# Four moves in the attention loop of a graph kernel: maxima stored to DRAM, values summed first, a second wait for GpSimd, four PSUM windows

## The chip, the cores and the metric

One Trainium2 chip, of which the program uses one core. The metric is the device time of one execution in microseconds (us); lower is better. The core has TensorE (PE, with its weight loads shown apart as PEld), VectorE (DVE), ScalarE (ACT), GpSimd (POOL) and SyncE (SP), which here only issues DMAs. The engines run their own instruction streams in order and wait for one another through semaphores.

## The reference, cut to what matters

The program computes four graph blocks one after the other on 12500 nodes of 64 features and 212500 edges sorted by their destination. Each block ends in a residual. The first three are sums over edges; the fourth, which the change touches, is an attention over the edges of each destination:

```python
d = gelu(layer_norm(gelu(layer_norm(x @ Wd1 + bd1, g1, b1)) @ Wd2 + bd2, g2, b2))
w1 = features @ W1; w2 = features @ W2; w3 = features @ W3
logits = w1[target] - w2[source] + d
seg_max = segment_max(logits, target)
e = exp(logits - seg_max[target])
denom = segment_sum(e, target)
a = e / denom[target]
out = segment_sum(a * (w3[source] + d), target)
```

## The kernel before, in words

The edges are padded and cut into chunks of 128; 16 chunks are a turn (104 turns), 8 chunks are a group (208 groups). Eight passes go over the edges, one for each aggregation. Passes 0 to 6 gather table rows by an indirect DMA of GpSimd (L650), one chunk at a time, multiply them by one-hot matrices on TensorE and add the result into `agg` on VectorE. The last pass, number 7, is the attention loop, and the change lies wholly in it, but for one instruction in the set-up.

In the attention loop the edges lie along the free axis: the 128 partitions are 64 features times two halves of the edge list (the even chunks of a group are in partitions 0 to 63, the odd ones in 64 to 127), so a group is a tile of 128 x 512. For group c, in buffer half h = c modulo 2:

- SP issues the loads of the group (`attention_loads`, L585 to L604): eight windows of the w1 table (L594), the edge part d (L595, `dt_in`), the destinations of the edges, broadcast over the partitions (L600, `dst_ab`), and two halves of the mask that marks where a destination begins (L603). All twelve count on one semaphore, `in3[h]`. The windows and d wait for `values_ready` of group c-2, the destinations and mask for `shift_ready` and `spread_ready` of group c-2.
- GpSimd gathers eight chunks (128 rows of 128 numbers each; columns 0 to 63 are -w2, columns 64 to 127 are w3) into `gathered`, after ScalarE has copied their indices into `idx` (L925), which ScalarE does when `values_ready` says that the rows of group c-2 have been read.
- TensorE sums the logits in PSUM (`logits`: d by the identity, L1817; eight gathered chunks by the identity, L1823; eight windows of w1 by the one-hot `spread`, L1834) and the values in another PSUM bank (`values`: d again, L1869; the other half of the gathered chunks, L1872). In `logits` the four chunks of one half of the partitions come first, then the four of the other; in `values` the two halves alternate.
- VectorE takes the running maximum with a scan (L1474), builds the shift of the old sums (L1478, L1481) and the excess (L1482); ScalarE takes the two exponentials (L929, L931); VectorE scans the sum of e (L1497), multiplies by the values (L1500) and scans the weighted sum (L1506). In between it builds the next `spread` (L1442) and the matrices `ends` that pick the last edge of each destination (L1451).
- TensorE turns the two sums (`turn_back`, L1848, L1851) and the maxima (`turn_maxima`, L1860) back to edges in rows, ScalarE copies them from PSUM (L911, L913, L917), and TensorE picks the ends (`collect`, L1808), eight products a group, one for each chunk. VectorE adds each to `agg` (L1156). An extra small product beside every second one (L1804) picks the maximum at one special edge, the last of the destination that lies across the two halves of the edge list (`star`).

The work of three groups is interleaved by hand. An iteration c of TensorE is: values(c), turn_back(c-1), logits(c+1), turn_maxima(c-1), with the eight `collect` of group c-2 put between the pieces by `between()`. An iteration of VectorE is group c with the eight additions of group c-2 between its steps, in a fixed order: the addition k waits for the collect k. The products of `collect` go in turn to two PSUM banks, `window3`.

## Time and profile before

| | |
|---|---|
| time of three runs | 16477.82 us median (16471.98 to 16481.75) |
| the profiled execution | 16483.96 us, of which its span is 16481.9 us |
| PE busy over the span | 12520.9 us (76%) |
| DVE busy | 10474.9 us (64%) |
| POOL busy | 11388.8 us (69%) |
| ACT busy | 3016.0 us (18%) |
| mean granted TensorE clock | 0.893 of full speed |

The span runs from the first to the last instruction of the profiled execution. Busy shares are averages over all stages; the attention loop is the last long stage, from about 13893 us, where the first scan of a maximum begins, to about 16385 us, where the last does. An fp32 product of TensorE is recorded as two matmuls, so the counts of those are twice the number of products.

### The profile page before, as it was taken

What the parts mean: (1) busy time and instruction counts of PE and PEld (TensorE: products, weight loads), DVE (VectorE), ACT (ScalarE), POOL (GpSimd) and SP (SyncE); (2) the same over time, 40 slices, a digit from 0 to 9 for tenths busy, and PEclk for the clock granted to TensorE, in tenths of its full rate; (3) what the DMA queues carried; (4) which work ended last, traced back from release to release, by engine and by line L of the source; (5) the groups of instructions that cost most, each with busy time, mean ns of one, the idle gap of its engine ahead of it and who ended that gap; (6) DMA issues with size and microseconds to landing.
All of it is one profiled execution on the core that took longest, in us unless ns stands there. A gap on an engine that the chain in (4) does not pass through costs nothing.

```text
span 16481.9 us, 281541 instructions
## 1 busy us (share of the span) xinstructions
PE 12520.9 (76%) x54826; PEld 6948.6 (42%) x54826; DVE 10474.9 (64%) x32727; ACT 3016.0 (18%) x4249; POOL 11388.8 (69%) x11204
## 2 busy tenths in 40 slices
PE   5666333336988888788888888888566667999998
PEld 3333222223333433444454445334222225777776
DVE  6666333335556555667767775666655556888888
ACT  0000000001000000133323332332222222222222
POOL 5777666666776677467767776777677774777775
PEclk9999999999998899799989997998555556999998
DMA  7811111114664566477767775666111113555564
GB/s 298 337 26 22 9 9 9 9 9 136 187 188 138 173 191 190 108 236 237 235 191 236 240 227 165 197 196 167 34 33 33 33 33 93 153 152 152 152 153 121
DMA packets 1508268, 2269.30 MB, mean 138 GB/s; under 512 B 728651, under 2 KB 932811, under 8 KB 1488940
## 3 DMA queue, kind: packets, MB, share of 16 engines
q1 hardware_dynamic: 1065744, 1740.76, 32.8%
q0 software_dynamic: 417280, 476.00, 14.7%
q10 hardware_dynamic: 24348, 42.84, 0.7%
q8 instruction: 289, 4.73, 0.1%
q14 instruction: 607, 4.97, 0.1%
HBM read 1926.62 MB, written 331.85 MB: 137 GB/s over the span
## 4 chain that ended last, share of the span: by engine, by line
PE 56%; DVE 16%; issue 14%; POOL 6%; DVEq 4%; DMA 4%; ACT 1%; POOLq 0%; SPq 0%; ACTq 0%
PE psum L1651 16%; PE psum L1635 13%; DVE wide L1232 7%; POOL ring L650 5%; PE psum L1808 4%; PE psum L1707 3%; PE psum L1710 3%; PE psum L1714 3%; PE psum L1834 3%; DVE ring L1142 3%; PE psum L1823 2%; DVEq L1159 2%; DVE agg L1156 2%; DMA ring<-table,idx 2%; PE psum L1595 2%
## 5 line engine op out<-in xcount | busy, mean ns | idle before, releaser
L650 POOL DMA_INDIRECT ring<-table,idx x10592 | 10479.0, 989 | 4042.0 <-issue 3052.8
L1635 PE MATMUL psum<-ring 128*64 128x128 f32 (+1 forms) x17856 | 4249.2, 346 | 3058.3 <-issue 1559.7
L1156 DVE TENSOR_TENSOR agg<-psum,agg 64x128 f32 (+1 forms) x10592 | 3000.5, 283 | 3356.9 <-PE psum L1635 2978.7
L1635 PEld LDWEIGHTS psum<-ring 128*64 128x64 f32 (+1 forms) x17856 | 2504.6, 181 | 5536.0 <-issue 4175.2
L1651 PE MATMUL psum<-xn_flat,stage 128*64 128x512 f32 (+3 forms) x8820 | 4066.7, 588 | 7.8 <-DMA xn_flat<-a_d 4.9
L1142 DVE TENSOR_SCALAR ring<-iota,dst_l,weight 128x128 f32<-128x128 f32 x7264 | 2570.1, 355 | 737.6 <-issue 514.6
L1651 PEld LDWEIGHTS psum<-xn_flat,stage 128*64 128x64 f32 (+1 forms) x8820 | 1321.8, 172 | 1347.5 <-issue 1303.0
L722 ACT COPY idx<-src_i 128x16 int32 (+1 forms) x558 | 112.8, 202 | 7098.0 <-PE psum L1635 7041.2
L1232 DVE RECIPROCAL wide<-wide 128x512 f32<-128x512 f32 x416 | 1389.9, 3341 | 0.6
L674 POOL DMA_INDIRECT a_d<-wide x544 | 857.8, 1577 | 536.6 <-DMA a_d<-wide 504.0
L1714 PE MATMUL psum<-hist_hi,stage 128*128 128x98 bf16 x3344 | 798.5, 243 | 408.6 <-DVE hist_hi L1281 395.4
L1312 DVE TENSOR_SCALAR wide<-psum,wide 128x128 f32<-128x128 f32 x544 | 190.4, 350 | 1228.0 <-PE psum L1731 1228.0
L1280 DVE TENSOR_SCALAR stage<-iota_b,hist_f 128x128 bf16<-128x128 bf16 x3344 | 880.9, 263 | 1.4
L1714 PEld LDWEIGHTS psum<-hist_hi,stage 128*128 128x128 bf16 x3344 | 329.7, 100 | 1279.2 <-DVE hist_hi L1281 824.0
L1281 DVE TENSOR_SCALAR hist_hi<-iota_b,hist_f 128x98 bf16<-128x98 bf16 x3344 | 859.2, 257 | 0.0
L804 ACT ACT_TABLE_LOAD x416 | 533.7, 1283 | 1068.9 <-DVE wide L1234 1064.9
L1710 PE MATMUL psum<-wide,blk 128*128 128x512 f32 x832 | 551.1, 749 | 42.3 <-ACT wide L794 36.3
L1707 PE MATMUL psum<-wide,mlp 6*128 6x512 f32 (+1 forms) x832 | 574.7, 778 | 2.9 <-ACT wide L804 1.3
L1142 DVE TENSOR_SCALAR ring<-iota,dst_l 128x128 f32<-128x128 f32 x1664 | 467.7, 281 | 143.5 <-PE psum L1635 134.5
L798 ACT ACT_TABLE_LOAD x415 | 532.4, 1283 | 9.3 <-issue 0.7
L804 ACT ACTIVATE wide<-wide,mlp_b 128x512 f32<-128x512 f32 x416 | 338.2, 813 | 989.1 <-DVE wide L1234 986.6
L1834 PE MATMUL psum<-wide 128*64 128x128 f32 x3328 | 495.6, 283 | 0.0
(249 smaller groups left out, 11880.5 us busy)
## 6 DMA issues: line engine op xcount, KB each, us to landing
xn_flat<-a_d SPq DMA_DIRECT2D x1960, 512.0 KB
a_d<-wide SPq DMA_DIRECT2D x9, 25088.0 KB, 175.7
ring<-table,idx POOLq DMA_INDIRECT x10592
wide<-in_dst_rows SPq DMA_DIRECT2D x208, 512.0 KB
stage<-table SPq DMA_DIRECT2D x490, 128.0 KB
wide<-w_table SPq DMA_DIRECT2D x1664, 32.0 KB
wide<-edge_d SPq DMA_DIRECT2D x208, 256.0 KB
wide<-mask_d SPq DMA_DIRECT2D x416, 128.0 KB
```

The lines of the kernel that those rows point to most:

```text
L650: pool.indirect_dma_start(gathered[:, k, 0:PASS_WIDTH[q]], None, table, bass.IndirectOffsetOnAxis(ap=idx[:, x, k:k + 1], axis=0))\
L804: act.activation((e_z, e_out)[par], e_y, ACT.Gelu, bias=mlp_b[:, par, 2:3], scale=mlp_b[:, par, 1:2]).then_inc(e_act, 1)
L1142: dve.tensor_scalar(onehot[:, k % ONEHOTS, :], iota[:], dst_l[:, bass.ds(col, 1)], scale, ALU.is_equal, ALU.mult).then_inc(onehot_ready, 1)
L1156: dve.tensor_tensor(to, (window3[k % 2] if q == 7 else window[k % 4])[0:w], to, ALU.add).then_inc(added, 1)
L1232: own.step(dve.reciprocal(e_sd, e_sd))
L1280: dve.tensor_scalar(hist_lo[:, k % HIST_RING, :], iota_b[:], hist_f[:, 0, k:k + 1], None, ALU.is_equal)
L1635: pe.matmul(window[k % 4][0:w], gathered[:, k, 0:w], onehot[:, k % ONEHOTS, :], start=True, stop=True)\
L1651: last = pe.matmul(dense[x][0:w, 0:cols], t_ring(job % SLOTS, w)[:, j, :], a_ring[:, e % SLOTS, j, 0:cols], start=job == 0 and j == 0, sto ...
L1707: pe.matmul(e_prod, w, x, start=True, stop=True).then_inc(e_mm, 1)
L1710: pe.matmul(e_var, blk[:], e_sq, start=True, stop=True).then_inc(e_mm, 1)
L1714: pe.matmul(hist, hist_lo[:, k % HIST_RING, :], hist_hi[:, k % HIST_RING, :], start=False, stop=False)\
L1834: last = pe.matmul(to, w1_win[:, h * GROUP + k, :], spread[:, 4 * s + j, :], start=False, stop=k == GROUP - 1, skip_group_check=True)
```

## The change

- The gathered table now holds -w2-w3 in its first half: one subtraction in the set-up. `start_logits(c+1)` puts d and the gathered w3 into the logit bank, which is then the values; ScalarE copies them to SBUF (`keep_values`, one 128 x 512 copy, ahead of its exponentials); `finish_logits(c+1)` then adds the gathered -w2-w3 and the w1 windows into the same bank, which makes it the logits. The products with d are one a group and no longer two. `start_logits` takes the chunks in the order of `logits`, one half of the partitions after the other.
- An iteration of TensorE is now: start_logits(c+1), turn_back(c-1), finish_logits(c+1).
- VectorE multiplies by the values in SBUF.
- The maxima aren't turned any more. ScalarE issues a DMA of each group's 128 x 512 maxima to DRAM (`m_d`) after its exponentials. At the end SP loads the 64 numbers of the one special edge from there; which edge it is comes from a count made before the loop (`star_count`). The small products L1804 and the transposes L1860 go.
- The indices are double-buffered and written earlier; GpSimd waits itself for `logits_ready` of group c-2 before it overwrites gathered rows.
- SP's loads of windows and d wait for `logits_ready` and not `values_ready` of group c-2.
- `window3` has four PSUM banks; `collect` waits for the addition four back, not two.

```diff
@@ -170,6 +170,7 @@
         w1_table = dram("w1_table", [NW, 64])
         edge_d = dram("edge_d", [P, HALF])
         mask_d = dram("mask_d", [2, HALF])
+        m_d = dram("m_d", [P, HALF])
...
@@ -303,13 +305,13 @@
         turned = flat[:, 3072:3072 + SC]
 
         window = [psum[:, 4 + k, 0:P] for k in range(4)]
-        window3 = [psum[:, 5 + k, 0:P] for k in range(2)]
+        window3 = [psum[:, k, 0:P] for k in (5, 6, 7, 2)]
         hist = psum[:, 0, 0:BLOCKS]
         e_prod, e_var = psum[:, 0, 0:UNIT], psum[:, 1, 0:UNIT]
         logit = [psum[:, 0, :], psum[:, 1, :]]
-        value = psum[:, 2, :]
-        o_back, s_back, m_back = psum[:, 3, :], psum[:, 4, :], psum[:, 3, :]
-        star = psum[0:D, 7, 0:1]
+        values_s = [xn_flat[:, BLOCKS * D:BLOCKS * D + GCOLS], sflat[:, GROUP * P:GROUP * P + GCOLS]]
+        o_back, s_back = psum[:, 3, :], psum[:, 4, :]
+        star_count = psum[0:1, 7, 0:1]
         dense = [psum[:, 2 + x, :] for x in range(2)]
...
+            sp.wait_ge(star_known, 1)
+
             def attention_loads(c, h):
                 begin = nc.values_load_multi_w_load_instructions(
                     base[0:1, bass.ds(c * GROUP, GROUP)], engines=[mybir.EngineType.SP], min_val=0, max_val=N_NODES,
                     skip_runtime_bounds_check_because="destinations are nodes")[1]
                 if not (isinstance(c, int) and c < 2):
 
-                    sp.wait_ge(values_ready, c - 1)
+                    sp.wait_ge(logits_ready, c - 1)
                 for k in range(GROUP):
                     sp.dma_start(w1_win[:, h * GROUP + k, :], w1_table[bass.ds(begin[k], P), :]).then_inc(in3[h], 16)
                 sp.dma_start(dt_in[:, h, :], edge_d[:, bass.ds(c * GCOLS, GCOLS)]).then_inc(in3[h], 16)
@@ -609,6 +616,13 @@
                     c = 2 * t + h
                     attention_loads(c, h)
...
@@ -698,17 +712,19 @@
                     for h in range(2):
                         pool.wait_ge(stored[h], 16 * stored_at(12))
                     pool.wait_ge(summed, PASS0(7))
-                    for t in turns(pool, TURNS):
-                        for g in range(2):
-                            c = 2 * t + g
-                            if isinstance(t, int):
-                                pool.wait_ge(idx_ready, TURN0(7) + 1)
-                            else:
-
-                                pool.wait_ge(idx_ready, TURN0(7) + c)
-                                settle(pool)
-                            for k in range(GROUP):
-                                gather(7, 0, g * GROUP + k)
+                    for j in turns(pool, TURNS // 2):
+                        for x in range(2):
+                            for g in range(2):
+                                c = 4 * j + 2 * x + g
+                                if isinstance(c, int) and c < 2:
+                                    pool.wait_ge(idx_ready, TURN0(7) + 1)
+                                else:
+                                    pool.wait_ge(idx_ready, TURN0(7) + c)
+
+                                    pool.wait_ge(logits_ready, c - 1)
+                                    settle(pool)
+                                for k in range(GROUP):
+                                    gather(7, x, g * GROUP + k)
 
 
         @block.scalar
@@ -908,31 +924,35 @@
                 if not (isinstance(c, int) and c < 2):
 
                     act.wait_ge(summed, PASS0(7) + (c - 1) * GROUP)
-                act.copy(os_rows[x][:, :, :, 0:64], o_back.rearrange("p (j s w) -> p j s w", j=4, s=2))\
-                    .then_inc(o_copied, 1)
-                act.copy(os_rows[x][:, :, :, 64:128], s_back.rearrange("p (j s w) -> p j s w", j=4, s=2))
-
-            def maxima_back(c, x):
-                act.wait_ge(m_turned, c + 1)
-                act.copy(m_rows[x], m_back.rearrange("p (j s w) -> p j s w", j=4, s=2)[:, :, 1, :])\
+                act.copy(os_rows[x][:, :, :, 0:64], o_back.rearrange("p (j s w) -> p j s w", j=4, s=2))
+                act.copy(os_rows[x][:, :, :, 64:128], s_back.rearrange("p (j s w) -> p j s w", j=4, s=2))\
                     .then_inc(rows_ready, 1)
 
-            for t in turns(act, TURNS):
-                for h in range(2):
-                    c = 2 * t + h
-
-                    act.wait_ge(values_ready, c + 1)
-                    act.copy(idx[:, 0, 8 * h:8 * h + 8], src_i[:, bass.ds((t + 1) * K + 8 * h, 8)]).then_inc(idx_ready, 1)
+            def keep_values(c, x):
+                act.wait_ge(values_ready, c + 1)
+                if not (isinstance(c, int) and c < 2):
+                    act.wait_ge(pw_ready, c - 1)
+                act.copy(values_s[x], logit[x]).then_inc(values_kept, 1)
+
+            keep_values(0, 0)
+            for j in turns(act, TURNS // 2, tail=1):
+                for g in range(4):
+                    c, h, x = 4 * j + g, g % 2, g // 2
+                    t = 2 * j + x
                     if not at_start(c):
-                        sums_back(c - 1, 1 - h)
+                        act.wait_ge(logits_ready, c)
+                    act.copy(idx[:, 1 - x, 8 * h:8 * h + 8], src_i[:, bass.ds((t + 1) * K + 8 * h, 8)])\
+                        .then_inc(idx_ready, 1)
+                    if not (isinstance(c, int) and c == GROUPS - 1):
+                        keep_values(c + 1, 1 - h)
                     act.wait_ge(shift_ready, c + 1)
                     act.activation(rr, rr, ACT.Exp).then_inc(factor_ready, 1)
                     act.wait_ge(excess_ready, c + 1)
                     act.activation(pp, pp, ACT.Exp).then_inc(p_ready, 1)
+                    act.dma_start(m_d[:, bass.ds(c * GCOLS, GCOLS)], mm[:, h, 1:GCOLS + 1]).then_inc(m_stored[h], 16)
                     if not at_start(c):
-                        maxima_back(c - 1, 1 - h)
+                        sums_back(c - 1, 1 - h)
             sums_back(GROUPS - 1, 1)
-            maxima_back(GROUPS - 1, 1)
 
             act.wait_ge(fix_dve, 1)
             act.activation(fix[0:D, 2:4], fix[0:D, 2:4], ACT.Exp).then_inc(fix_act, 1)
...
@@ -969,6 +989,7 @@
                 dve.sem_inc(dve_setup, 1)
 
                 link(dve.tensor_scalar(l3_w[:, 0:64], l3_w[:, 0:64], -1.0, None, ALU.mult))
+                link(dve.tensor_tensor(l3_w[:, 0:64], l3_w[:, 0:64], l3_w[:, 64:128], ALU.subtract))
                 link(dve.tensor_scalar(l0_minus[:, 0, :], l0_b[:], -1.0, None, ALU.mult))
                 link(dve.tensor_scalar(l0_minus[:, 1, :], l0_prelu[:], -1.0, None, ALU.mult))
 
@@ -1153,7 +1174,7 @@
                     dve.wait_ge(added, n)
                 w = PASS_WIDTH[q]
                 to = agg[0:w, bass.ds(begin, P)]
-                dve.tensor_tensor(to, (window3[k % 2] if q == 7 else window[k % 4])[0:w], to, ALU.add).then_inc(added, 1)
+                dve.tensor_tensor(to, (window3[k % 4] if q == 7 else window[k % 4])[0:w], to, ALU.add).then_inc(added, 1)
 
             def window_begins(col, n):
                 return nc.values_load_multi_w_load_instructions(
...
@@ -1468,7 +1492,7 @@
                 o, o_old, s, s_old = oo[:, h, :], oo[:, 1 - h, :], ss[:, h, :], ss[:, 1 - h, :]
                 if not (isinstance(c, int) and c < 2):
 
-                    dve.wait_ge(m_turned, c - 1)
+                    dve.wait_ge(m_stored[h], 16 * t)
                 dve.wait_ge(in3[h], 16 * IN3 * (t + 1))
                 dve.wait_ge(logits_ready, c + 1)
                 own.step(dve.tensor_tensor_scan(m[:, 1:GCOLS + 1], mask[:, h, :], logit[h], m[:, 0:1], ALU.add,
@@ -1496,8 +1520,8 @@
                 dve.wait_ge(p_ready, c + 1)
                 own.step(dve.tensor_tensor_scan(s, rr, pp, s_old[:, GCOLS - 1:GCOLS], ALU.mult, ALU.add))
                 add(5)
-                dve.wait_ge(values_ready, c + 1)
-                dve.tensor_tensor(pw, pp, value, ALU.mult).then_inc(pw_ready, 1)
+                dve.wait_ge(values_kept, c + 1)
+                dve.tensor_tensor(pw, pp, values_s[h], ALU.mult).then_inc(pw_ready, 1)
                 add(6)
                 own.wait()
...
@@ -1792,7 +1816,8 @@
             pe.wait_ge(finished, 11 * STEPS)
             pe.wait_ge(z_ready, 11 * STEPS)
             pe.wait_ge(star_ready, 1)
-            pe.matmul(star, zeros_b[:, 0:64], zeros_b[:, 0:1], start=True, stop=False)
+            pe.wait_ge(star_counted, 1)
+            pe.matmul(star_count, small[:, 6:7], small[:, 7:8], start=True, stop=True).then_inc(star_counted, 1)
 
...
@@ -1800,15 +1825,13 @@
                 n = PASS0(7) + c * GROUP + k
                 if k == 0:
                     pe.wait_ge(rows_ready, c + 1)
-                if s == 1:
-                    pe.matmul(star, m_rows[x][:, j, :], star_sel[:, bass.ds(c * 4 + j, 1)], start=False, stop=False)
                 if k % 4 == 0:
                     pe.wait_ge(ends_ready, 2 * c + 1 + k // 4)
-                pe.wait_ge(added, n - 1)
-                pe.matmul(window3[k % 2], os_rows[x][:, j, s, :], ends[k // 4][:, k % 4, :], start=True, stop=True)\
+                pe.wait_ge(added, n - 3)
+                pe.matmul(window3[k % 4], os_rows[x][:, j, s, :], ends[k // 4][:, k % 4, :], start=True, stop=True)\
                     .then_inc(summed, 1)
 
-            def logits(c, t, h, between, halfway=None):
+            def start_logits(c, t, h, between):
 
                 pe.wait_ge(in3[h], 16 * IN3 * (t + 1))
                 if not (isinstance(c, int) and c < 2):
@@ -1820,12 +1843,24 @@
                         k = 2 * j + s
                         to = logit[h][s * D:(s + 1) * D, j * P:(j + 1) * P]
                         pe.wait_ge(gathered_s[h * GROUP + k], 16 * (TURN0(7) + t + 1))
+                        last = pe.matmul(to, gathered[:, h * GROUP + k, 64:128], ident[:], start=False,
+                                         stop=k == GROUP - 1, skip_group_check=True)
+                        if k == GROUP - 1:
+                            last.then_inc(values_ready, 1)
+                        if j == 3:
+                            between()
+
+            def finish_logits(c, t, h, between):
+
+                pe.wait_ge(values_kept, c + 1)
+                for s in range(2):
+                    for j in range(4):
+                        k = 2 * j + s
+                        to = logit[h][s * D:(s + 1) * D, j * P:(j + 1) * P]
                         pe.matmul(to, gathered[:, h * GROUP + k, 0:64], ident[:], start=False, stop=False,
                                   skip_group_check=True)
                         if j == 3:
                             between()
-                if halfway:
-                    halfway()
                 for s in range(2):
                     pe.wait_ge(spread_ready, 2 * c + s + 1)
                     for j in range(4):
@@ -1852,30 +1887,8 @@
                 last.then_inc(turned_back, 1)
                 between()
 
-            def turn_maxima(c, h):
-
-                pe.wait_ge(o_copied, c + 1)
-                settle(pe)
-                for j in range(4):
-                    last = pe.transpose(m_back[:, j * P:(j + 1) * P], mm[:, h, 1 + j * P:1 + (j + 1) * P], ident[:])
-                last.then_inc(m_turned, 1)
-
-            def values(c, h, between):
-
-                between()
-                if not at_start(c):
-
-                    pe.wait_ge(pw_ready, c)
-                pe.matmul(value, ident[:], dt_in[:, h, :], start=True, stop=False, skip_group_check=True)
-                for k in range(GROUP):
-                    j, s = k // 2, k % 2
-                    last = pe.matmul(value[s * D:(s + 1) * D, j * P:(j + 1) * P], gathered[:, h * GROUP + k, 64:128],
-                                     ident[:], start=False, stop=k == GROUP - 1, skip_group_check=True)
-                    if k == GROUP // 2 - 1:
-                        between()
-                last.then_inc(values_ready, 1)
-
-            logits(0, 0, 0, lambda: None)
+            start_logits(0, 0, 0, lambda: None)
+            finish_logits(0, 0, 0, lambda: None)
             for t in turns(pe, TURNS, tail=1):
                 for h in range(2):
                     c = 2 * t + h
@@ -1887,24 +1900,20 @@
                             collect(c - 2, h, collected[0])
                             collected[0] += 1
 
-                    values(c, h, between)
+                    last = isinstance(c, int) and c == GROUPS - 1
+                    if not last:
+                        start_logits(c + 1, t + h, 1 - h, between)
                     if not at_start(c):
                         turn_back(c - 1, 1 - h, between)
-                    if not (isinstance(c, int) and c == GROUPS - 1):
-                        logits(c + 1, t + h, 1 - h, between,
-                               None if at_start(c) else lambda: turn_maxima(c - 1, 1 - h))
-                    else:
-                        turn_maxima(c - 1, 1 - h)
+                    if not last:
+                        finish_logits(c + 1, t + h, 1 - h, between)
                     while not at_start(t) and collected[0] < GROUP:
                         between()
             for k in range(GROUP):
                 collect(GROUPS - 2, 0, k)
             turn_back(GROUPS - 1, 1, lambda: None)
-            turn_maxima(GROUPS - 1, 1)
             for k in range(GROUP):
                 collect(GROUPS - 1, 1, k)
-            pe.matmul(star, zeros_b[:, 0:64], zeros_b[:, 0:1], start=False, stop=True).then_inc(fix_pe, 1)
-
             pe.wait_ge(fix_dve, 2)
             pe.wait_ge(fix_act, 1)
```

## Rows read from the trace of the kernel before

**Rows 1.** Stretch, length; busy us (count) of PE, PEld, DVE, ACT, POOL; PEclk, DMA share, GB/s.

```profile
13896.00:16390.00 2494.00, 2488.52 (x18181) 1820.35 (x18180) 2149.06 (x4129) 557.68 (x1243) 1947.35 (x1648) 1.00 0.59 152
```

**Rows 2.** The chain that ended last, one iteration: start us, us, what.

```profile
14902.94 0.86 PE psum L1869 x2
...
14904.39 0.06 PE psum L1804
...
14904.87 0.59 PE psum L1872 x8
14905.45 0.59 PE psum L1848 x4
...
14907.33 0.86 PE psum L1817 x2
14908.19 1.02 PE psum L1823 x8
14909.20 0.42 PE psum L1808 x2
...
14911.06 0.44 PE psum L1860 x4
14911.50 0.58 PE psum L1834 x4
```

**Rows 3.** Timeline of that iteration: start us, us, engine, line, operation.

```profile
14905.18 0.28 DVE L1156 TENSOR_TENSOR agg<-psum,agg 128x128 f32 x1
14905.38 0.68 DVE L1481 TENSOR_TENSOR wide<-wide 128x512 f32<-128x512 f32 x1
...
14905.64 3.96 SPq L594 DMA_DIRECT2D wide<-w_table  x8
...
14909.13 0.30 PEld L1808 LDWEIGHTS psum<-wide,stage 128*128 128x128 f32 x2 [0.17 <-issue]
...
14909.77 0.29 DVE L1156 TENSOR_TENSOR agg<-psum,agg 128x128 f32 x1 [0.81 <-PE psum L1808]
14909.78 0.33 SPq L595 DMA_DIRECT2D wide<-edge_d  x1
...
14910.43 0.39 SPq L600 DMA_DIRECT2D wide<-in_dst_rows  x1
...
14919.10 0.30 PEld L1817 LDWEIGHTS psum<-wide,ident 128*128 128x128 f32 x2
```

**Rows 4.** Busy time by stretch, with DMA share, around the loads.

```profile
14911.00:14916.00 5.00, 5.00 (x35) 3.48 (x35) 4.46 (x8) 0.37 (x1) 4.09 (x4) 1.00 0.82 230
...
14917.50:14918.00 0.50, 0.50 (x6) 0.50 (x6) 0.50 (x2) 0.20 (x1) 0.20 (x2) 1.00 0.00 0
```

**Rows 5.** The same for a group early in the loop.

```profile
14205.50:14206.00 0.50, 0.50 (x8) 0.46 (x4) 0.50 (x3) 0.00 (x0) 0.33 (x1) 1.00 0.04 8
```

**Rows 6.** Timeline of SP before it.

```profile
14199.80 0.38 SPq L600 DMA_DIRECT2D wide<-in_dst_rows  x1
```

**Rows 7.** Waits in 2000 us of the loop (166 groups): total, times, longest.

```profile
DVE agg L1156 <- PE psum L1808: 239.6, 415, 0.8
```

**Rows 8.** Timeline of DVE, a later iteration.

```profile
15018.40 1.27 DVE L1497 TENSOR_TENSOR_SCAN wide<-wide 128x512 f32<-128x512 f32 x1
...
15019.83 0.68 DVE L1500 TENSOR_TENSOR wide<-wide,psum 128x512 f32<-128x512 f32 x1
...
15021.26 1.28 DVE L1506 TENSOR_TENSOR_SCAN wide<-wide 128x512 f32<-128x512 f32 x1
```

**Rows 9.** Timeline of POOL beside it.

```profile
15018.50 1.93 POOL L650 DMA_INDIRECT ring<-table,idx  x1 [0.30 <-issue]
15020.73 0.94 POOL L650 DMA_INDIRECT ring<-table,idx  x1 [0.30 <-issue]
```

**Rows 10.** Busy time by stretch in earlier stages.

```profile
13000.00:13250.00 250.00, 164.65 (x447) 70.69 (x448) 147.73 (x425) 68.19 (x80) 189.22 (x200) 0.56 0.17 33
...
4000.00:4250.00 250.00, 222.19 (x796) 93.05 (x795) 144.09 (x685) 2.45 (x12) 183.77 (x192) 0.92 0.62 184
```

33 lines of the change are left out of this document (23 added, 10 removed).

## The prediction

> **What bounds the kernel now.** Read the stretches first. Over the attention loop PE is busy 2488.5 of 2494 us at a granted clock of 1.00, DVE 2149.1 and POOL 1947.4 [rows 1]: TensorE seems to be the bound, and nothing outside this loop is changed. Then the chain of waits: one iteration of TensorE goes from 14902.94 to 14914.99, all of it on PE, so a group takes 12.05 us [rows 2]. (207 such iterations are the 2491 us between the first and the last maximum scan.) So two questions decide: what an iteration of TensorE costs after the change, and which of the things that today just arrive in time no longer do. The timeline answers the second: it shows SP's loads as well as the engines [rows 3].
>
> **The change part by part.**
>
> *TensorE, what goes.* The second product with d, 0.86 us; the transposes of the maxima, 0.44; the small products of the special edge, which take 0.06 where they stand beside other 64-wide work, four times, and 0.21 in one place, 0.39 in all by the chain's pieces [rows 2]; 0.15 because the transposes L1848 (0.59) will follow a 128-wide product as L1860 does now (0.44). Together 1.84.
>
> *TensorE, what comes.* The values are no longer summed in the order of L1872, which alternates between the two halves of the output partitions, but in that of L1823. Four products (x8 in the chain) cost 0.58 to 0.59 in the first and 1.02 in the second order, eight of them 1.17 and 2.04: plus 0.87, and 0.06 for a piece hidden there now [rows 2]. Net: 12.05 - 1.84 + 0.93 = 11.14 us an iteration. Over 206 iterations at this pace alone the kernel would gain 187 us.
>
> *VectorE.* Its instructions stay the same: 2149.1 us over 2494 are 10.4 a group [rows 1], and with issue gaps I make it about 10.7, an estimate. Its waits for `collect` are 239.6 us in 166 groups, 1.44 each [rows 7]; they shrink to what is left of 11.14. The four windows take away TensorE's small wait for additions. VectorE alone allows 11.14.
>
> *ScalarE.* It is busy 558 of 2494 us [rows 1], 2.7 a group. The copy of the values costs about 0.6 more and the DMA issue about 0.35 (SP's row for 256 KB is 0.33 [rows 3]), less the copy of the maxima. It copies values while VectorE still forms the shift, so the exponentials are no later than now, when they wait for the copies of the sums. Nothing, as long as the copy ends before `finish_logits`, which starts after turn_back, about 1.5 us later. Without that cover it costs its excess over it, below 0.6.
>
> *SP's loads, the step that decides.* Before: the windows are issued from 14905.64, d at 14909.78, the destinations at 14910.43; the DMA engines are 0.82 busy at 230 GB/s from 14911 to 14916 and quiet from 14917.5 [rows 3, 4]. I read the time from the issue of the destinations to the last landing as X = 7.0 us. The product with d that waits for all twelve loads comes at 14919.10 [rows 3]: 1.7 us to spare. Early in the loop X is 5.9 (issued at 14199.80, quiet from about 14205.5 [rows 5, 6]).
>
> After: the product with d is the first of an iteration and no longer the eleventh piece; it comes 4.4 us earlier in the iteration (14907.33 against 14902.94 [rows 2]). The windows may start when the logits of group c-2 are done, that is about 2.8 us earlier (14905.64 against about 14902.8 [rows 3]), and the iteration is 0.9 shorter. So 1.7 to spare becomes 1.7 + 2.8 - 4.4 - 0.9 = 0.8 short. And a second limit comes in: the destinations and the mask wait for the shift of group c-2. VectorE's second addition stands in front of the shift and waits for the second `collect`, which now comes after both blocks of values: 0.86 + 1.02 + 0.42 + 1.02 = 3.3 after the iteration starts [rows 2], 3.5 with the first weight load. From a `collect` to its addition is 0.64 (14909.13 to 14909.77), from an addition to L1481 0.2, L1481 0.68 [rows 3], SP's reaction 0.3. So the destinations are issued 5.3 us after the iteration's first product, and land at 5.3 + X. The first product of the next iteration waits for them: T = 5.35 + X, if that is more than 11.14. The wait delays the shift by as much, so it feeds itself: TensorE's saving doesn't help this loop.
>
> *X after the change.* The loads of d no longer overlap with those of the destinations (now 0.65 apart [rows 3], then 2 or more); moving 256 KB at 230 GB/s [rows 4] takes 1.1, of which about half went into X: minus 0.5. The store of the maxima, 256 KB too, is issued about 1.3 us after the destinations, into engines that are already 0.82 busy [rows 4]: between nothing (it fits into the idle 0.18 of 5 us, 0.9) and 1.1. From X = 7.0 that gives 6.5 to 7.6, from the early 5.9 0.5 less or more of the same. I take 7.05, the upper half, since these engines are shared packet by packet: T = 12.4 us.
>
> *GpSimd.* Its own wait for `logits_ready` costs nothing: indices come a group ahead. A gather needs 0.94 us undisturbed plus a gap of 0.30 [rows 9], eight are 9.95; they now must start after `logits_ready` of c-2, at the start of an iteration, and be landed in the next but one by 1 to 3 us: at 12.4 this holds. See the second rival.
>
> *Head and tail.* The count, its product, and the load of the star at the end stand beside other work; one wait more or less, within 3 us either way. I take 0.
>
> **The sum.** 206 x (12.40 - 12.05) = +72 us on the profiled execution's 16484 is 16556. That execution is 6 us above the median of the runs, so 16550.
>
> **The rivals.**
>
> *The loads stay hidden, TensorE is the bound.* T = 11.14: 16484 - 187 - 6 = 16291. It needs X below 5.8 throughout. For it: early groups are near that [rows 5, 6], and the separation from d helps. Against: later X is 7.0 and DMA traffic grows by 256 KB a group. In between, X = 6.3 gives T = 11.65 and 16390.
>
> *GpSimd becomes the bound.* A gather that starts inside a VectorE scan ends 0.75 us after that scan: 15018.50 lasts 1.93, to 15020.43, and the scan L1497 ended at 15019.67; the next, beside L1500, which reads PSUM, takes 0.94 [rows 8, 9]. The mean is 1947.35 / 1648 = 1.18 [rows 1], so eight with gaps take 11.9 of 12.05 already. After the change L1500 reads both inputs from SBUF: 0.68 us a group more in which a gather is held. Held time by chance phase is the sum of half the squared durations over the period: before, six of 0.68 and two of 1.28 give 3.03 / 12.05 = 0.25 a gather (8 x (1.245 + 0.25) = 12.0, as seen), after 3.26; T = 8 x 1.245 + 8 x 3.26 / T gives 12.15. Time: +21, 16500, little change. Against: the phases are not chance, and at 12.4 eight gathers fit by this count too. The Trainium skill says the same of the port: "SBUF — State Buffer", section "SBUF: two separate sides", states that a VectorE instruction with two SBUF inputs and a GpSimd operation that reads SBUF exclude each other for the whole instruction; the trace agrees for the start of a gather (1.93 against 0.94 [rows 9]). By that rule the saving of TensorE would be lost even with the loads hidden.
>
> *The store costs in full, and TensorE's clock falls with its new waits.* TensorE would wait 1.3 of 12.4 us. A stage with PE busy 222 of 250 us has a granted clock of 0.92, one with PE busy 165 of 250 has 0.56 [rows 10]; the attention loop, never idle, has 1.00 [rows 1]. At 0.92 the 3.3 us of the loop stretch by 0.3, with X = 7.6: T = 13.2, +240, 16720. It decides once X is above 7.6 or the clock below 0.95.
>
> **How the numbers follow.** No change is within 0.2%, 33 us, about what measurements can tell; that is T between 11.88 and 12.2. Loads bound (the forecast) 0.52, of which 0.03 faster, 0.06 same, 0.43 slower. TensorE bound 0.20, faster. GpSimd bound 0.23: 0.07 faster, 0.08 same, 0.08 slower. Clock 0.05, slower. Together faster 0.30, same 0.14, slower 0.56. The forecast's own range is 16440 (X = 6.5) to 16680 (X = 7.7); for 8 in 10 it must reach into the first rival: 16330 to 16690.
>
> **What would show it.** TensorE idle ahead of the first product with d, released by SP's loads (mask or destinations), about 1.2 us a group, and PE busy at 0.9 of the loop: right. L1823-like rows of the values at 1.02 for four: right for the 0.93. The destinations issued right after L1481: right for T = 5.35 + X. If PE stays busy throughout and a group takes 11.1, X is wrong; if PE waits at the gathered chunks, and POOL never waits, the second rival holds. If the first product waits for nothing, the forecast is wrong whatever the time.

## The result

After the change the kernel takes 16654.97 us (median of four runs, 16640.85 to 16662.67) against 16475.82 for the kernel before (four runs, 16471.98 to 16481.75): a ratio of 1.0107 with a 95% interval of 1.009 to 1.0125. It is slower by 1.1%, where 0.4% was forecast.

The page of the kernel after: its span, busy time of TensorE, TensorE's busy share and granted clock in 40 slices, bytes moved, and the shares of the chain that ended last by engine.

```profile
span 16660.8 us, 275748 instructions
PE 12397.8 (74%) x51914; PEld 6897.3 (41%) x51914; DVE 10441.2 (63%) x32730; ACT 3075.3 (18%) x4249; POOL 11170.2 (67%) x11204
PE   5666333337887888688888888986666668988887
PEclk9999999999997999799989988997555557999998
q10 hardware_dynamic: 54300, 97.38, 1.6%
PE 45%; DVE 17%; issue 14%; DMA 11%; POOL 5%; DVEq 4%; SPq 2%; ACT 1%; POOLq 0%; ACTq 0%
```

A slice is 416.5 us, so the attention loop is the last six slices and most of the one before them: TensorE's digit there is 8, once 9 and at the end 7. The queue q10 has moved 97.38 MB, 54.54 more than the page of before says (42.84): these are the 208 stores of 256 KB of maxima. DMA has 11% of the chain that ended last.

The windows of the kernel after (columns as in [rows 1]): the stretch of the loop that [rows 1] shows of before, and one slow iteration.

```profile
13896.00:16390.00 2494.00, 2209.47 (x14316) 1658.18 (x14317) 1963.79 (x3847) 575.44 (x1160) 1622.61 (x1549) 0.98 0.62 164
15660.00:15670.00 10.00, 8.29 (x44) 5.62 (x44) 5.62 (x12) 0.59 (x1) 6.50 (x7) 0.83 0.65 173
```

PE is busy 2209.5 of 2494 us where it was busy 2488.5 [rows 1]. GpSimd starts 1549 gathers in that stretch and not 1648, so the loop is slower by 6%; a gather takes 1622.61 / 1549 = 1.05 us on the mean, less than the 1.18 of before. Neither engine is the bound.

The waits of the kernel after between 14000 and 16000 us (engine, line, what it waited for: us in total, times, longest).

```profile
DVE agg L1177 <- PE psum L1831: 403.4, 308, 4.7
POOL ring L664 <- PE psum L1869: 291.8, 114, 4.8
PE psum L1840 <- DMA wide<-mask_d: 213.3, 155, 2.5
PEld psum L1840 <- DMA wide<-mask_d: 136.4, 78, 2.8
```

The product with d, L1840, waits for SP's load of the mask, 213.3 us in 155 groups, 1.38 each. No such wait is among the rows of before. The chain shows what is in front of it, one iteration (start us, us, what):

```profile
15002.42 1.12 PE psum L1840 x2
15003.54 1.02 PE psum L1846 x8
15004.56 0.42 PE psum L1831 x2
15004.97 1.02 PE psum L1846 x8
15005.99 0.43 PE psum L1831 x2
...
15006.79 0.66 DVE wide L1505
...
15007.65 0.39 SPq L607
...
15008.84 6.09 DMA wide<-mask_d
...
15014.97 0.70 PE psum L1840
```

From the product with d over both blocks of values to the second `collect` (L1831), the shift (L1505), SP's issue of the destinations (L607) and the landing of the mask, and then the next product with d. TensorE's later pieces, the turning back and the logits, are not in it. The first part is 15007.65 - 15002.42 = 5.23 us, the second 15014.97 - 15007.65 = 7.32: a group of 12.55.

The times of the two loops by the scan of the maximum, which each group has once (208 of them), with the figures of the experiments told below (us; T is the mean distance of two scans; "half clock" counts the stretches in the loop with the granted clock at its lower level, 1.2 GHz):

| kernel | first scan | last scan | end | T mean | T median | half clock |
|---|---|---|---|---|---|---|
| before | 13893.1 | 16384.5 | 16481.9 | 12.036 | 12.05 | 1 |
| after | 13909.5 | 16570.7 | 16660.8 | 12.856 | 12.70 | 32 |
| split_loads | 13901.1 | 16310.3 | 16400.2 | 11.639 | 11.65 | 1 |
| values_alternate | 13908.6 | 16463.8 | 16554.0 | 12.344 | 11.99 | 44 |
| no_store | 13896.4 | 16415.6 | 16505.5 | 12.170 | 12.23 | 5 |
| before_values_in_halves | 13898.7 | 16565.3 | 16663.3 | 12.882 | 12.49 | 0 |
| all_three | 13906.2 | 16381.8 | 16471.1 | 11.959 | 11.96 | 2 |
| all_three_values_in_psum | 13889.2 | 16362.6 | 16454.4 | 11.949 | 11.96 | 2 |
| split_no_store | 13903.3 | 16252.4 | 16341.9 | 11.348 | 11.22 | 1 |
| head_only | 13889.0 | 16560.3 | 16650.5 | 12.905 | 12.71 | 38 |
| addition_behind_shift | 13891.7 | 16435.3 | 16524.8 | 12.288 | 12.26 | 9 |
| split_and_head | 13867.3 | 16279.7 | 16369.9 | 11.654 | 11.66 | 2 |
| split_head_addition | 13860.3 | 16218.5 | 16308.9 | 11.392 | 11.35 | 1 |

The spans differ by 16660.8 - 16481.9 = 178.9 us. The loop has 207 x (12.856 - 12.036) = 170 of them, the stretch ahead of its first scan 16, and 7 come back behind the last scan (97.4 to 90.1 us).

Two parts of that are not the wait alone. The timeline of the kernel after (start us, us, engine, line, operation), ahead of the loop and in one slow iteration:

```profile
13873.07 0.36 SPq L585 DMA_DIRECT2D stage<-in_dst_next  x1
13890.39 3.99 SPq L601 DMA_DIRECT2D wide<-w_table  x8
...
15663.05 1.27 DVE L1498 TENSOR_TENSOR_SCAN wide<-wide,psum 128x512 f32<-128x512 f32 x1
15663.82 1.89 PE L1840 MATMUL psum<-wide,ident 128*128 128x512 f32 x2 [1.71 <-DMA wide<-mask_d]
15665.64 1.96 PE L1846 MATMUL psum<-ident,ring 128*64 128x128 f32 x8
...
15667.95 1.09 PE L1846 MATMUL psum<-ident,ring 128*64 128x128 f32 x8
...
15677.61 1.27 DVE L1498 TENSOR_TENSOR_SCAN wide<-wide,psum 128x512 f32<-128x512 f32 x1
```

First: SP issues its first loads of the loop 17.3 us after L585; it waits there for `star_known`, the count's product and VectorE's copy of it, which end at 13889. In the kernel before, the same two issues are 1.5 us apart. Second: at 15663.82, behind a wait of 1.71 us, the product with d takes 1.89 and the first block of values 1.96 where they take 1.12 and 1.02 elsewhere; the second block is back at 1.09. The granted clock of the stretch is 0.83 (the window above). That iteration takes 15677.61 - 15663.05 = 14.56 us, 1.9 more than the median. 31 intervals of the 207 are at least 1.3 above the median; they are some 1.9 longer than their neighbours, together some 57 to 60 us.

### The profile page after: what moved, and what is told of

Same layout as the page of the kernel before. It is cut to its first block, busy times and chain, and to the rows that moved or that the text cites. A ratio compares the mean times of both kernels' runs of the same rounds, so it can differ in the third digit from the quotient of the medians.

```text
span 16660.8 us, 275748 instructions
## 1 busy us (share of the span) xinstructions
PE 12397.8 (74%) x51914; PEld 6897.3 (41%) x51914; DVE 10441.2 (63%) x32730; ACT 3075.3 (18%) x4249; POOL 11170.2 (67%) x11204
## 3 DMA queue, kind: packets, MB, share of 16 engines
q10 hardware_dynamic: 54300, 97.38, 1.6%
## 4 chain that ended last, share of the span: by engine, by line
PE 45%; DVE 17%; issue 14%; DMA 11%; POOL 5%; DVEq 4%; SPq 2%; ACT 1%; POOLq 0%; ACTq 0%
PE psum L1675 16%; PE psum L1659 13%; DMA wide<-mask_d 8%; DVE wide L1253 7%; POOL ring L664 5%; PE psum L1731 3%; PE psum L1734 3%; PE psum L1738 3%; PE psum L1846 3%; DVE ring L1163 3%; DVEq L1180 2%; DVE agg L1177 2%; DMA a_d<-wide 2%; DMA ring<-table,idx 2%; PE psum L1619 2%
## 5 line engine op out<-in xcount | busy, mean ns | idle before, releaser
L664 POOL DMA_INDIRECT ring<-table,idx x10592 | 10260.3, 969 | 4440.8 <-issue 3073.1
```

The source lines that it names most:

```text
L664: pool.indirect_dma_start(gathered[:, k, 0:PASS_WIDTH[q]], None, table, bass.IndirectOffsetOnAxis(ap=idx[:, x, k:k + 1], axis=0))\
```

## The experiments

Most of the edits below take one link out of the chain L1840, L1846, L1831, L1505, L607, landing; the later ones combine them. Ratios are against the kernel before, on the same chip.

### The loads' semaphore in two (split_loads)

The kernel after waits with its product with d for one semaphore that counts all twelve loads of a group, the destinations and the mask too, though d and the windows were issued well before. Here the late ones have their own.

```
 in3 = [sem("in3_0"), sem("in3_1")]
+in3_late = [sem("in3l_0"), sem("in3l_1")]
-IN3 = GROUP + 4
+IN3 = GROUP + 1
 sp.dma_start(dst_ab[:, h], ...)
-    .then_inc(in3[h], 16)
+    .then_inc(in3_late[h], 16)     # the two halves of the mask likewise
 # VectorE, spread_out and the scan of the maximum:
-dve.wait_ge(in3[h], 16 * IN3 * (t + 1))
+dve.wait_ge(in3_late[h], 48 * (t + 1))
```

> The changed kernel, but the destinations and the two halves of the mask count on a semaphore of their own, which only VectorE waits for; TensorE's product with d waits for the eight windows and d alone. My theory (the product with d waits for the mask's landing, and that loop sets the pace: T = 5.35 + X): TensorE's idle time of 1.2 to 1.5 us ahead of the product goes, T falls from 12.86 to between 11.15 (TensorE's own sum) and 11.8, so the kernel takes 16280 to 16430 us, and the short falls of the clock go with the idle time. Rival (GpSimd is held by VectorE's two-input instructions as long as these take): T stays at about 12.15, 16500 us, and TensorE now waits at the gathered chunks (L1846). Rival (the store to DRAM is what costs): little changes, 16600 to 16660 us.

Measured: 16394.18 us, ratio 0.9948 (0.9931 to 0.9964). The window and the waits of split_loads between 14000 and 16000 us:

```profile
14000.00:16000.00 2000.00, 1960.43 (x12727) 1446.05 (x12726) 1750.17 (x3441) 511.75 (x1032) 1552.42 (x1376) 1.00 0.67 180
```

```profile
PEld psum L1847 <- DMA ring<-table,idx: 84.7, 199, 1.3
PE psum L1847 <- DMA ring<-table,idx: 34.2, 82, 1.0
POOL ring L665 <- PE psum L1870: 19.9, 10, 2.0
```

The wait for the mask is gone, and the half clock with it (32 stretches to 1). T falls by 1.22 us, more than the 0.82 that the change had added. What is left is a wait of the values' products (L1847) for gathered rows, 84.7 / 172 = 0.5 us a group on the weight load. So the late loads were the bound, and they bound TensorE only through the shared count: VectorE, which does need destinations and mask, has time for them: among its waits in split_loads there is none for a load. GpSimd is now close behind: a gather takes 1552.42 / 1376 = 1.13 us, and eight of them with their gaps of 0.30 are 11.4 of the 11.64.

### The values in alternating order (values_alternate)

```
-for s in range(2):
-    for j in range(4):
-        k = 2 * j + s
+for k in range(GROUP):
+    j, s = k // 2, k % 2
 ...
-        if j == 3:
+    if k % 4 == 3:
         between()
```

> The changed kernel with one edit: start_logits takes the gathered chunks in the old order of the values, which alternates between the two halves of the output partitions. Two prices are tested. The order itself: eight products should take 1.17 us and not 2.04. And the loop: these products stand in the 3.5 us between the product with d and the addition ahead of the shift, so by T = 5.35 + X the iteration gets shorter by the whole 0.87, the kernel takes about 16655 - 180 = 16475 us. If the pace were set by TensorE's sum, the same 180 would go, but without any idle time before the product; if by GpSimd or by the DMA engines' throughput alone, less than 40 us would go.

Measured: 16546.04 us, ratio 1.0038 (1.0026 to 1.0051). The median of T fell by 0.71 us, from 12.70 to 11.99, but the mean by 0.51 only, since the loop has 44 stretches at half clock. The window and two waits of values_alternate between 14000 and 16000 us:

```profile
14000.00:16000.00 2000.00, 1744.46 (x11997) 1266.58 (x11996) 1652.72 (x3244) 482.47 (x972) 1416.53 (x1299) 0.97 0.64 170
```

```profile
POOL ring L664 <- PE psum L1868: 155.9, 60, 5.1
PE psum L1840 <- DMA wide<-mask_d: 250.3, 163, 2.7
```

A shorter way from the product with d to the destinations moves the whole loop, as T = (way to the issue) + X says; TensorE's wait stays, 250.3 / 163 = 1.54 us each, and its clock keeps falling behind it. The edit was worth about 110 us of time and not 180: the order of the values matters through the path (from the product with d to the issue of the destinations it is 4.40 us in the median and not 5.24), but the clock took a part back, 12 stretches more or some 23 us, and so did X, 7.55 us on the mean and not 7.40, another 31.

### No store of the maxima (no_store)

This kernel leaves the store out and reads the number of the special edge from another tensor, so the output of one destination is not the reference's.

```
-act.dma_start(m_d[:, bass.ds(c * GCOLS, GCOLS)], mm[:, h, 1:GCOLS + 1]).then_inc(m_stored[h], 16)
 ...
-dve.wait_ge(m_stored[h], 16 * t)
+dve.wait_ge(p_ready, c - 1)
```

> The changed kernel without the DMA that stores the maxima (the number at the one special edge is then read from another tensor, so one destination's output is not the reference's). Theory: the store takes 256 KB through the engines that carry the destinations and the mask, X falls by 0.5 to 1.0, T by as much, 16450 to 16550 us. Rival: the store fits into the idle share of the DMA engines, X doesn't move, and the time stays within 30 us of 16655.

Measured: 16508.3 us, ratio 1.0016 (1.0006 to 1.0026). The median of T fell by 0.47 us, and the stretches at half clock from 32 to 5. In the chain of no_store the mask lands after:

```profile
15005.25 5.33 DMA wide<-mask_d
15010.57 0.12 issue
15010.70 1.12 PE psum L1837 x2
```

5.33 us against 6.09 with the store. The store costs 0.5 to 0.75 us on the path, inside the 0 to 1.1 of the prediction. It also takes most of the half clock away, and its waits for the mask between 14000 and 16000 us are 147.4 us in 151 groups against 213.3 in 155, shorter but not gone. Which of the two, shorter waits or less traffic, spares the clock, this run alone doesn't tell. addition_behind_shift below does: it keeps the store, shortens the same wait to 1.08 us, and has 9 stretches at half clock. So shorter waits are enough.

### The order of the values alone, in the kernel before (before_values_in_halves)

```
-for k in range(GROUP):
-    j, s = k // 2, k % 2
+for s in range(2):
+    for j in range(4):
+        k = 2 * j + s
 ...
-        if k == GROUP // 2 - 1:
+            if k == 6:
                 between()
```

> The kernel before with one edit: the values (L1872) are summed in the order of L1823, four chunks of one half of the output partitions, then four of the other. TensorE bounds the loop there, so each iteration costs 0.87 us more, 206 of them 180 us: 16655 us. Rival: if TensorE's busy 12.05 us hid waits (GpSimd at 11.9 of 12.05, VectorE at 10.7), the kernel would lose clearly less than 180, at most 100.

Measured: 16662.96 us, ratio 1.011 (1.0093 to 1.0126); the mean of T rose by 0.85 us where 0.87 was expected (its distances alternate between about 12.5 and 13.3, hence the median in the table). The window of before_values_in_halves:

```profile
14000.00:16000.00 2000.00, 2000.00 (x13630) 1498.36 (x13629) 1643.34 (x3097) 416.90 (x929) 1364.84 (x1240) 1.00 0.55 142
```

PE is busy throughout at full clock: here TensorE is the bound, and the price of the order stands alone. The prediction's term of 0.87 for eight products is confirmed. Alternating between the two halves of the output partitions, four 64-wide fp32 products take 0.58 to 0.59, one half after the other 1.02. The Trainium skill states in "TensorEngine Tiling (Array Packing)", section "Key Properties", that "Different tiles can execute LdWeights and Matmul in parallel"; this run agrees, and puts the overlap at about 0.11 us a product.

### Split loads, the wait moved, the values alternating (all_three)

The third edit, also run alone below, moves SP's wait for the count behind the loop, to where the edge is needed:

```
-sp.wait_ge(star_known, 1)
 def attention_loads(c, h):
     ...
+sp.wait_ge(star_known, 1)
 at = nc.values_load_multi_w_load_instructions(
```

> Three edits of the changed kernel together: split loads (late loads on a semaphore of their own), values in alternating order, and SP's wait for the counted edge moved from before its first loads to before the load that needs it. After split_loads (11.64 us a group, GpSimd issuing gathers nearly without a pause) two theories remain for what bounds the loop. GpSimd, held by VectorE's two-input instructions: the 0.87 us that TensorE saves an iteration bring nothing, T stays between 11.4 and 11.65, and only the 13 us ahead of the loop go: 16330 to 16385 us. TensorE, with short waits: T falls to about 10.9, 16240 us.

Measured: 16477.2 us, ratio 0.9991 (0.9982 to 1.0). Both expectations missed: it is slower than split_loads alone, though TensorE has less to do. The window, two waits and the timeline of all_three:

```profile
14000.00:16000.00 2000.00, 1852.18 (x12372) 1317.75 (x12368) 1702.31 (x3343) 496.92 (x1002) 1592.36 (x1338) 1.00 0.67 175
```

```profile
POOL ring L664 <- issue: 387.7, 1272, 0.3
PEld psum L1845 <- DMA ring<-table,idx: 227.4, 337, 1.2
```

```profile
15000.18 1.62 POOL L664 DMA_INDIRECT ring<-table,idx  x1 [0.31 <-issue]
15000.98 0.26 DVE L1177 TENSOR_TENSOR agg<-psum,agg 128x128 f32 x1
15001.16 0.68 DVE L1524 TENSOR_TENSOR wide<-wide,stage 128x512 f32<-128x512 f32 x1
15001.76 0.28 DVE L1177 TENSOR_TENSOR agg<-psum,agg 128x128 f32 x1
15001.96 1.27 DVE L1530 TENSOR_TENSOR_SCAN wide<-wide 128x512 f32<-128x512 f32 x1
15002.11 1.87 POOL L664 DMA_INDIRECT ring<-table,idx  x1 [0.30 <-issue]
...
15004.29 0.94 POOL L664 DMA_INDIRECT ring<-table,idx  x1 [0.30 <-issue]
```

GpSimd never pauses: its longest idle time is 0.3 us, the gap between two gathers. A gather takes 1592.36 / 1338 = 1.19 us, and 8 x (1.19 + 0.30) = 11.92, next to the 11.96 of the loop. The gather that starts at 15002.11 inside a scan from SBUF (15001.96 to 15003.23) lasts 1.87, one beside nothing of that kind 0.94. This is the prediction's second rival, GpSimd bound through the port it shares with VectorE, and it appears as soon as the loads are out of the way and TensorE is quick.

### Is it the product that reads the values from SBUF? (all_three_values_in_psum)

Here ScalarE keeps the values in a PSUM bank again, as a second bank beside it; `window3` has two banks.

```
-values_s = [xn_flat[:, BLOCKS * D:BLOCKS * D + GCOLS], sflat[:, GROUP * P:GROUP * P + GCOLS]]
+values_s = [psum[:, 7, :], psum[:, 2, :]]
-window3 = [psum[:, k, 0:P] for k in (5, 6, 7, 2)]
+window3 = [psum[:, k, 0:P] for k in (5, 6)]
```

> all_three with the copied values in two PSUM banks and not in SBUF, so that VectorE's product with them has one SBUF input only; window3 is back to two banks. If GpSimd is the bound through this port, a gather is held in 6.64 us of an iteration and no longer in 7.32: T falls by about 0.1 to 0.3 us against all_three, 20 to 60 us. If GpSimd's pace doesn't depend on that instruction: same time as all_three, or up to 35 us more through the two banks.

Measured: 16473.77 us, ratio 0.9987 (0.9978 to 0.9996), T 11.949 against 11.959. No gain, and the mean of a gather is 1.19 us in both: that VectorE reads the values from SBUF isn't what holds the gathers here. The trace of all_three says why. Between 14000 and 16000 us the product L1524 runs 167 times, and in none of these does a gather start while it runs; each time one is under way already. So the 0.68 us that the prediction counted for it does not come in at all, in this order of the two engines. The run changed two things at once, the place of the values and the banks of `window3`; it shows no price of two banks where GpSimd sets the pace, and says nothing of them elsewhere.

### Split loads without the store (split_no_store)

Both edits at once.

```
+in3_late = [sem("in3l_0"), sem("in3l_1")]     # and the waits on it, as in split_loads
-act.dma_start(m_d[:, bass.ds(c * GCOLS, GCOLS)], mm[:, h, 1:GCOLS + 1]).then_inc(m_stored[h], 16)
```

> split_loads without the store of the maxima (one destination's output is not the reference's). With the late loads off TensorE's path the store should cost only what it delays the gathers: if GpSimd bounds the loop, less than 30 us below split_loads' 16394. If the landing of the gathers bounds it (TensorE waited 0.7 us a group for them there), T falls by 0.2 to 0.4, 16310 to 16350 us.

Measured: 16361.06 us, ratio 0.9919 (0.9904 to 0.9934); T 11.35 against 11.64. The window and its waits for gathered rows:

```profile
14000.00:16000.00 2000.00, 1987.58 (x13043) 1484.36 (x13042) 1794.56 (x3528) 505.77 (x1056) 1562.58 (x1410) 1.00 0.63 162
```

```profile
PEld psum L1844 <- DMA ring<-table,idx: 32.8, 98, 1.2
PE psum L1844 <- DMA ring<-table,idx: 11.4, 28, 0.9
```

TensorE's wait for gathered rows falls from 84.7 to 32.8 us on the weight load and PE is busy 0.99. So with the loads split the store still costs 0.29 us a group, inside the 0.2 to 0.4 that were expected if the landing of the gathers is the bound. (The time is 11 us above the range given for it; this chip's kernel before is 14 us slower than the one of split_loads.) That it acts through the landing of the gathers, which share the 16 DMA engines with it, fits these waits, but it is not shown: a gather on GpSimd itself is shorter too, 1562.58 / 1410 = 1.11 us against 1.13, which for eight is 0.16 of the 0.29.

### Where did SP's wait go? (head_only)

Only the wait for `star_known` is moved.

```
-sp.wait_ge(star_known, 1)      # ahead of attention_loads
+sp.wait_ge(star_known, 1)      # ahead of the read of the edge's number, behind the loop
```

> The changed kernel with SP's wait for the counted edge moved from before its first loads to before the load that needs it. In the trace of the changed kernel the first scan begins 14 us later, counted from the last addition before the loop, than in the kernel before. If that wait is the cause, 12 to 14 us go, 16641 us; if the cause is the longer set-up on VectorE, 2 or less.

Measured: 16678.24 us, ratio 1.0112 (1.0097 to 1.0128). By time alone this shows no gain over the 1.0107 of the change. The timeline of head_only shows that the head is quicker:

```profile
13864.94 0.36 SPq L585 DMA_DIRECT2D stage<-in_dst_next  x1
13866.41 3.99 SPq L599 DMA_DIRECT2D wide<-w_table  x8
```

1.5 us between the two and not 17.3, and the first scan at 13889.0 and not 13909.5. 8 of these 20 us are there at L585 already, ahead of the edit; the other 12 are the moved wait. The other traces agree: from L585 (L580 in the kernel before) to the first scan it is 22.4 us before, 34 to 37 in the six kernels that have the wait ahead of the loads, and 24 to 25 in the five that have it behind them. In this pair the loop took the 12 us back: T 12.905, 38 stretches at half clock. They are less than what those vary by from kernel to kernel, so as time they stay unresolved. Between split_loads and split_and_head the first scan is 34 us earlier, but 24 of these lie ahead of L585, and the two ratios, 0.9948 and 0.995, are the same within their intervals: not resolved there either.

### The second addition behind the shift (addition_behind_shift)

```
 own.step(dve.tensor_tensor(rr, mask[:, h, :], m[:, 0:GCOLS], ALU.add))
-add(1)
 own.wait()
 dve.tensor_tensor(rr, rr, m[:, 1:GCOLS + 1], ALU.subtract).then_inc(shift_ready, 1)
+add(1)
```

> The changed kernel with one instruction moved: VectorE's second addition of a group (add(1), which waits for the second collect) comes behind the second shift instruction and no longer ahead of it. Nothing is left out. Theory: the loop through the second collect, the addition, the shift, SP's issue and the landing of the mask sets the pace (12.56 us in the middle of the loop: 5.24 from the product with d to the issue of the destinations, 7.3 to the landing). The shift then hangs on the first collect, about 0.8 us earlier, and the loop gives about 11.8: T falls by 0.6 to 0.8 and the time by 120 to 170 us against the changed kernel's 1.0107. Rival: SP's own chain (windows first, 4.9 us, then the destinations) or the DMA engines' throughput set the pace, and the shift's place doesn't matter: within 30 us.

Measured: 16519.32 us, ratio 1.004 (1.0025 to 1.0056); T 12.856 to 12.288, 9 stretches at half clock. That is about 110 us and 0.57 us of T, both a little under the least that was expected (120 and 0.6). One addition of 0.28 us stood on the path, not for its own length but because it waits for the second `collect`, which comes after both blocks of values. The wait for the mask is 163.7 us in 152 groups after that, 1.08 each. The loop is still bound by the loads; only its way to the issue of the destinations is shorter.

### Which of the three made it slow, and the best of them (split_and_head, split_head_addition)

Split loads and the moved wait, first without and then with the addition behind the shift; the values stay in halves.

```
 # both: in3_late as in split_loads, sp.wait_ge(star_known, 1) behind the loop
 # split_head_addition alone:
-add(1)
 own.wait()
 dve.tensor_tensor(rr, rr, m[:, 1:GCOLS + 1], ALU.subtract).then_inc(shift_ready, 1)
+add(1)
```

> split_loads with SP's wait for the counted edge moved behind its loads. T stays 11.64 (GpSimd and the landing of its gathers), the first scan begins 12 to 14 us earlier: 0.9940 of the kernel before against 0.9948. It also tells what made all_three slower than split_loads (11.96 against 11.64 us a group): if T stays 11.64 here, it was the alternating order of the values; if T is 11.9, it was the moved wait.

> split_and_head with the second addition behind the shift as well. The late loads and their landing are no longer waited for by TensorE, so an earlier shift should bring nothing by that way: T between 11.5 and 11.7, 0.9930 to 0.9945 of the kernel before. Rival: as the gathers are held by VectorE's two-input instructions, moving one of these moves GpSimd's pace, and T changes by 0.2 or more either way.

Measured: split_and_head 16372.02 us, ratio 0.995 (0.9937 to 0.9964), T 11.654. So in all_three it was the alternating order, not the moved wait. split_head_addition 16333.05 us, ratio 0.9931 (0.9917 to 0.9945), T 11.392. Its window, two of its waits, and behind them the same two of split_and_head:

```profile
14000.00:16000.00 2000.00, 1982.41 (x12981) 1477.06 (x12980) 1793.30 (x3509) 523.83 (x1052) 1557.75 (x1404) 1.00 0.67 184
```

```profile
DVE agg L1177 <- PE psum L1831: 189.5, 173, 2.3
PEld psum L1846 <- DMA ring<-table,idx: 45.2, 128, 1.1
```

```profile
DVE agg L1177 <- PE psum L1831: 251.6, 340, 2.3
PEld psum L1846 <- DMA ring<-table,idx: 86.3, 200, 1.7
```

It beats both kernels, by 0.7% the one before. The addition was expected to matter little once the loads are split; it is worth 0.26 us a group still, as the rival had it (0.2 or more): VectorE waits 189.5 us for `collect` and not 251.6, a gather takes 1557.75 / 1404 = 1.11 us and not 1.13, which for eight is some 0.16 of the 0.26, and TensorE's wait for gathered rows halves, from 86.3 to 45.2 us. That the addition's place acts through the phase of VectorE against the gathers is argued from these numbers, not shown by itself.

## Why the prediction was right, and where it was wrong

**The mechanism: right.** The forecast was that TensorE's own saving is lost because its first product now waits for SP's last loads, which wait for the shift. The chain of after is that, link by link, and split_loads, which removes that wait and nothing else, turns +1.1% into -0.5%.

**TensorE's own sum, 11.14: near.** The work was confirmed in both directions: 0.85 measured for the 0.87 of the values' order, and the fastest ninth of split_head_addition, with hardly a wait left, has T = 11.19.

**From the first product to the destinations, 5.35: right.** 5.23 in the iteration shown, 5.24 in the median of the loop.

**X = 7.05: too small, and the first step that failed.** From the issue of the destinations to the next product with d it is 7.32 in the iteration shown. By tenths of the loop it is 7.0, 6.9, 7.1, 7.4, 7.4, 7.5, 7.7, 7.7, 7.6, 7.7 on the mean, 7.40 over all. The store's part, 0.5 to 0.75, was within its bounds, near the 0.55 taken. So the credit of 0.5 for the loads of d that no longer overlap was mostly not there: X in no_store is 6.9 on the mean (6.4 early, 7.2 late), hardly below the 7.0 of before. Why X grows through the loop is open; the kernel before shows the same drift (5.9 and 7.0 in [rows 3, 5, 6]), and the prediction took its middle value for the whole loop and not its late one. With the iterations at full clock at 12.57 instead of 12.40, this term, less the 0.1 by which the first part is shorter than forecast, is 0.17 x 207 = 35 us.

**The clock: the second step that failed.** The forecast left it at 1.00 and gave its fall to a rival of 0.05. It fell, not throughout to 0.92 as that rival had it, but in 32 stretches, with a mean of 0.98 over the loop: about 57 us, estimated from the 31 long intervals above. Rival and forecast do not exclude each other, as their chances had assumed; the wait that the forecast itself predicted is what the clock fell behind. It should have been a term of the sum.

**Head and tail, taken as 0: the third.** The head cost 14 us from L585 on, 12 of them through SP's wait for `star_known`, in front of the loads of the first group: a wait added on a queue, with everything that is queued behind it, the very thing the prediction set out to count. The tail gave 7 back.

**The sum once more.** Forecast +72. Add 35 for X, 57 for the clock, 14 and 2 for the stretch ahead of the loop, take off 7: 173 of 178.9.

**GpSimd, VectorE, ScalarE: no bound in the kernel after.** 8 x (1.05 + 0.30) = 10.8 of 12.86 us for the gathers; VectorE waits 403.4 us for `collect` between 14000 and 16000 us. The second rival was wrong for this kernel but nearly holds in split_loads (11.4 of 11.64) and holds in all_three. Its price, though, was not a matter of chance phases: a gather takes 1.05 us in after, 1.13 in split_loads, 1.19 in all_three. Its extra 0.68 for the values in SBUF did not show in all_three_values_in_psum, and the row that the prediction read beside it was misread: the gather of 0.94 us at 15020.73 does not start beside L1500, which ends at 15019.83 + 0.68 = 15020.51 [rows 8, 9]. It starts while VectorE is idle. (Two side sums are slightly off as well and change nothing: that rival's own formula gives 12.11 and not 12.15, and X = 6.3 gives 16396 and not 16390.)

**"The loads stay hidden", 16291: fell** with the waits for the mask. The best of the versions here, split_head_addition at 0.9931, would be 16364 on the scale of that forecast (16478 for the kernel before), 73 us short of it.

## What to carry to other kernels

When an instruction moves ahead in an iteration, read what its semaphore counts, not what the instruction needs: here a product that needs d alone waited with one count for eleven other loads, and splitting the count was worth 1.6%. A transfer that "just arrives in time" in the trace of before is to be costed with its late value in the loop, and a forecast wait of TensorE brings its clock into the same sum. Of a wait added to a queue, list what is behind it once, at the start, too.

## What the runs showed of the hardware

**The clock falls behind short waits.** The granted clock went from 2.4 to its lower level, 1.2 GHz, in 32, 38 and 44 places of the loops in which TensorE waited some 1.4 to 1.5 us in every group for a load (after, head_only, values_alternate), in 5 and 9 where that wait was 1.0 to 1.1 (no_store, addition_behind_shift), and in 0 to 2 where there was none of that kind. Each place made its iteration about 1.9 us longer. In the kernel after, TensorE's last idle time of over 0.5 us before each of the 32 falls was 1.55 us or longer (up to 2.54, and once 6.56 near the start of the loop), where the median of these idle times is 1.51; in addition_behind_shift, with a median of 1.16, it was 1.56 or longer before each of the 9. The loop of all_three was idle 0.89 us a group too, in pieces of mostly 0.8 us, and its clock fell in 2 places. The stretch of after as a whole was busy 0.89 and had a clock of 0.98.

**A gather waits for VectorE only as it starts.** A gather that starts while VectorE runs an instruction with two inputs from SBUF ends about 0.75 us after the end of a scan and 0.82 after that of another such instruction, and takes 0.94 undisturbed; in the timeline of all_three the scan ends at 15003.23 and the gather at 15003.98. One that starts beside no such instruction takes 0.94 even when one begins meanwhile, as all 346 of this kind do in all_three between 14000 and 16000 us: one that is under way is not held. The Trainium skill gives the cause in "SBUF — State Buffer", section "SBUF: two separate sides": the shared pair of ports is an exclusive lock, held for a whole instruction. The traces agree where VectorE is first. Where the gather is first they don't, and the measurement decides: VectorE's scans take 1.27 us and its other such instructions 0.68 whether a gather is under way as they start or not.
